# The last unit of a scan: its transposes, its residual and its tail, and the order of two activations in the prologue

## The edit

- In the last unit the transposes use bank 3 instead of the bank of OFF and ST.
- For batch 1, the product with g and the addition of x1 are done on the sum of the first seven groups, during the unit before the last, from buffers of their own (`end_g`, `end_x1`); the last group's part is scaled by rrms and g and added at the end.
- The last out projection signals tile by tile, and the matmuls of the sum of squares stand behind its second tile instead of its fourth. In the last step the residual `y_lo` waits for `y_hi` and no longer for the square, and the square waits for the residual.
- In the prologue, ACT's tanh of the channel tile stands ahead of the two exponentials of `act_scale`.

```diff
@@ bank_of
+            if un.last and job[0] == "T":
+                return 3
@@ sp_back
-                sp.wait_ge(out_ready, TB)
-            sp.dma_start(x1_b, x1_dram[:, n * TB:(n + 1) * TB, :]).then_inc(back[n], 16)
+                sp.dma_start(end_x1[:], x1_dram[:, TB:NT - 1, :]).then_inc(back[n], 16)
...
-            sp.dma_start(g_b, g_dram[:, n * TB:(n + 1) * TB, :]).then_inc(back[n], 16)
+            sp.dma_start(g_b if n == 0 else end_g[:], g_dram[:, rows_of, :]).then_inc(back[n], 16)
+        def sp_back_last(sp):
+            sp.wait_ge(out_ready, 1)
+            sp.dma_start(end_x1[:, 0, :], x1_dram[:, NT - 1, :]).then_inc(back[1], 16)
+        def pool_product(pool, n, t):
+            pool.wait_ge(op_took, (UNITS - NB if n == 0 else UNITS - NB - 1) * TB + t + 1)
+            pool.wait_ge(back[n], 32)
+            nc.gpsimd.tensor_tensor(acc[:, n * TB + t, :], acc[:, n * TB + t, :],
+                                    g_b[:, t, :] if n == 0 else end_g[:, t, :], ALU.mult).then_inc(product_ready, 1)
@@ sp_unit
+                if un.u == UNITS - NB - 1 and k == 1:
+                    sp_back(sp, 1)
+                if un.u == UNITS - NB and k == 5:
+                    sp_back_last(sp)
@@ pe_last
-            pe_op(pe, v, KC - 1, (0, 1))
-            pe_op(pe, v, KC - 1, (2, 3))
-            pe.wait_ge(took["OFF"], v.at(KC, KC - 1))
-            pe_ssq(pe, v, bank(v, ("OFF", 0, KC - 1)))
+            for t in range(TB):
+                if t == 2:
+                    pe.wait_ge(took["OFF"], v.at(KC, KC - 1))
+                    pe_ssq(pe, v, bank(v, ("OFF", 0, KC - 1)))
+                pe_op(pe, v, KC - 1, (t,), each=True)
@@ act_sq
+            if un.last and k == KC - 1:
+                act.wait_ge(y_lo_ready, un.at(KC, k))
@@ act_unit
-                    act_scale(act, *two_on, not un.scans)
+                if two_on and un.scans:
+                    act_scale(act, *two_on)
                 if tile:
                     act_tanh(act, *tile)
+                if two_on and not un.scans:
+                    act_scale(act, *two_on, True)
@@ dve_y_lo
-            dve.wait_ge(sq_ready, un.at(KC, k))
+            if un.last and k == KC - 1:
+                dve.wait_ge(y_hi_ready, un.at(KC, k))
+            else:
+                dve.wait_ge(sq_ready, un.at(KC, k))
@@ dve_unit (and likewise pool_unit, with pool_product at 2 <= k < 2 + TB)
-                if un.last and 3 <= k < 3 + TB:
-                    dve_total(dve, k - 3)
+                if un.u >= UNITS - NB and 3 <= k < 3 + TB:
+                    dve_total(dve, 1 - un.b, k - 3)
@@ dve_last
-            for t in range(TB):
-                dve_out_tile(dve, v, t)
-                if t:
-                    product(dve, nc.vector.tensor_tensor, TB + t - 1)
-                if t > 1:
-                    dve_total(dve, TB + t - 2)
-            product(dve, nc.vector.tensor_tensor, NT - 1)
-            for t in (NT - 2, NT - 1):
-                dve_total(dve, t)
+            dve.wait_ge(out_ready, NT)
+            for t in range(TB + 1):
+                if t < TB:
+                    dve.wait_ge(op_done, UNITS * KC + t)
+                    nc.vector.scalar_tensor_tensor(end_g[:, t, :], ps_o[:, t, :], rrms[:, t:t + 1], end_g[:, t, :],
+                                                   ALU.mult, ALU.mult).then_inc(op_took, 1)
                 if t:
+                    dve.wait_ge(op_took, (UNITS - 1) * TB + t)
+                    nc.vector.tensor_tensor(acc[:, TB + t - 1, :], acc[:, TB + t - 1, :], end_g[:, t - 1, :],
+                                            ALU.add).then_inc(out_ready, 1)
```

More of the change, by code:

```diff
@@ L1502, in mixer @@
         ssq = sb("s_ssq", [P, SEQ])
+        end_x1 = sb("s_end_x1", [P, TB - 1, D])
+        end_g = sb("s_end_g", [P, TB, D])
         meansq = sb("s_meansq", [P, TB])
@@ L1635, in mixer @@
         g_b = w_lo[:].rearrange("p b (h d) -> p (b h) d", d=D).bitcast(F32)
-        def ffn_b(t):
-            return g_b[:, t % TB, :]
         def sp_back(sp, n):
+            rows_of = slice(n * TB, (n + 1) * TB)
             if n == 0:
                 sp.wait_ge(w_lo_ready, UNITS * NLOAD)
-            else:
-                sp.wait_ge(out_ready, TB)
-            sp.dma_start(x1_b, x1_dram[:, n * TB:(n + 1) * TB, :]).then_inc(back[n], 16)
+            if n == 0:
+                sp.dma_start(x1_b, x1_dram[:, rows_of, :]).then_inc(back[n], 16)
+            else:
+                sp.dma_start(end_x1[:], x1_dram[:, TB:NT - 1, :]).then_inc(back[n], 16)
@@ L1647, in sp_back @@
             if n == 0:
+                sp.wait_ge(tile_ready, UNITS * NCONV)
+            else:
                 for slot in weights.g_stored:
                     sp.wait_ge(slot, 16 * NT // 4)
-                sp.wait_ge(tile_ready, UNITS * NCONV)
-            sp.dma_start(g_b, g_dram[:, n * TB:(n + 1) * TB, :]).then_inc(back[n], 16)
[L1653 to L1663, removed]
+            sp.dma_start(g_b if n == 0 else end_g[:], g_dram[:, rows_of, :]).then_inc(back[n], 16)
[7 more added lines that the diff above has]
+                                    g_b[:, t, :] if n == 0 else end_g[:, t, :], ALU.mult).then_inc(product_ready, 1)
@@ L1665, in sp_out, with dve_total @@
+        def dve_total(dve, n, t):
+            dve.wait_ge(product_ready, (t if n else TB + t) + 1)
+            dve.wait_ge(back[n], 48 if n and t == TB - 1 else 32)
+            nc.vector.tensor_tensor(acc[:, n * TB + t, :], acc[:, n * TB + t, :],
+                                    x1_b[:, t, :] if n == 0 else end_x1[:, t % (TB - 1), :], ALU.add).then_inc(out_ready, 1)
         def sp_out(sp, tiles):
             for t in tiles:
-                sp.wait_ge(out_ready, t + 1)
+                sp.wait_ge(out_ready, TB + t + 1)
@@ L1723, in sp_last @@
         def sp_last(sp):
-            sp_out(sp, range(TB))
-            sp_back(sp, 1)
-            sp_out(sp, range(TB, NT))
+            sp_out(sp, range(NT))
             sp.wait_ge(out_stored, 16 * NT)
@@ L1771, in pe_state, with pe_op @@
             mm.then_inc(done["ST"], 1)
-        def pe_op(pe, v, k, tiles):
+        def pe_op(pe, v, k, tiles, each=False):
             if tiles[0] == 0:
@@ L1781, in pe_op @@
                                   wo_lo[:, k % 2, :], k == 0, k == KC - 1)
-            if tiles[-1] == TB - 1:
+            if each or tiles[-1] == TB - 1:
                 mm.then_inc(op_done, 1)
@@ L2165, in dve_last @@
             dve_ssq(dve, v, bank(v, ("OFF", 0, KC - 1)))
-            dve_rrms(dve, v)
-            for t in range(TB):
-                dve_out_tile(dve, v, t)
-                if t:
-                    product(dve, nc.vector.tensor_tensor, TB + t - 1)
-                if t > 1:
-                    dve_total(dve, TB + t - 2)
-            product(dve, nc.vector.tensor_tensor, NT - 1)
-            for t in (NT - 2, NT - 1):
-                dve_total(dve, t)
+            dve.wait_ge(rms_ready, UNITS)
+            nc.vector.reciprocal(rrms[:], rms[:]).then_inc(rrms_ready, 1)
+            dve.wait_ge(rrms_ready, UNITS)
+            dve.wait_ge(out_ready, NT)
[4 more added lines that the diff above has]
+                                                   ALU.mult, ALU.mult).then_inc(op_took, 1)
+                if t:
+                    dve.wait_ge(op_took, (UNITS - 1) * TB + t)
+                    nc.vector.tensor_tensor(acc[:, TB + t - 1, :], acc[:, TB + t - 1, :], end_g[:, t - 1, :],
+                                            ALU.add).then_inc(out_ready, 1)
         def pool_w(pool, v, c):
@@ L2221, in pool_unit @@
                         pool_w(pool, v, c)
-                if un.last and 2 <= k < 2 + TB:
-                    product(pool, nc.gpsimd.tensor_tensor, k - 2)
+                if un.u >= UNITS - NB and 2 <= k < 2 + TB:
+                    pool_product(pool, 1 - un.b, k - 2)
         def schedule(eng, unit, end):
```

## The computation

```python
hBC = silu(causal_conv(proj_hBC, conv_w, conv_b))        # channel tiles: hid, B, C
M = einsum('bcihn,bcjhn->bcijh', Ch, Bh) * L             # L = exp(segsum(A))
Y_diag = einsum('bcijh,bcjhp->bcihp', M, hc)             # DIAG
states = einsum('bclhn,bhcl,bclhp->bchpn', Bh, decay_states, hc)   # ST
Y_off = einsum('bclhn,bchpn,bhcl->bclhp', Ch, prev_states, exp(A_cs))  # OFF
y = Y_diag + Y_off + D_res
yg = y * silu(gate)
ygr = yg * rsqrt(mean(yg * yg, over each of 8 groups) + EPS)
s = residual + (ygr * gnorm_w) @ out_proj_w.T            # out projection
g = silu(_L1_ffn_ref(xn, ...))
return x1 + s * g                                        # x1: output of layer 0
```

## The kernel as it stood

| what | value |
|---|---|
| time, median of 3 runs | 2046.75 us (2043.87 to 2047.35) |
| the profiled execution: time, span | 2046.94 us, 2045.0 us |
| busy share of the span: PE, DVE, ACT, POOL | 96%, 78%, 72%, 60% |
| chain that ended last: share of PE | 75% |
| 1870 to 1976 us (mostly the unit before the last): PE, DVE, POOL busy | 103.80, 85.19, 64.41 of 106 us |
| 1870 to 1985 us: idle of DVE ahead of its 10 carried-state products (L2081) | 14.7 us, ended by PE's OFF |
| 2001 to 2024 us (last unit): PE, DVE, ACT, POOL busy | 19.42, 18.15, 15.01, 20.10 of 23 us |
| 2034.2 to 2045 us (behind the last matmuls): DVE busy | 7.88 of 10.8 us |
| the square of y in the last step (L1933) | 0.59 us |

### Its profile

The page is one execution under the profiler, slowest core; times in us unless marked ns, Lnnn a source line. Parts: engine busy times, 40 slices in busy tenths (PEclk is TensorE's granted clock), DMA queues, the critical chain, the costliest instruction groups (busy, mean ns, idle before and its releaser), DMA issues.

```text
span 2045.0 us, 32827 instructions
## 1 busy us (share of the span) xinstructions
PE 1966.0 (96%) x10898; PEld 1579.4 (77%) x10898; DVE 1586.2 (78%) x2979; ACT 1481.9 (72%) x2970; POOL 1229.3 (60%) x848
## 2 busy tenths in 40 slices
PE   7997899998999999999999999999999999999986
PEld 6573667676888888888888888888888888888865
DVE  7766788756777878777887787878787877878777
ACT  5234766646777878787878787878787877878774
POOL 5543667644656666656666566566656656666655
PEclk9999999999999999999999999999999999999999
DMA  5513323443334243323333333333333334243433
GB/s 203 190 55 113 112 83 103 124 164 116 118 103 129 91 132 114 129 91 129 105 128 123 111 117 105 116 128 117 108 114 117 117 103 129 92 132 113 130 108 119
DMA packets 114328, 242.00 MB, mean 118 GB/s; under 512 B 23665, under 2 KB 24689, under 8 KB 113522
## 3 DMA queue, kind: packets, MB, share of 16 engines
q1 hardware_dynamic: 110322, 227.32, 34.2%
q0 software_dynamic: 3840, 12.59, 2.0%
HBM read 227.01 MB, written 12.85 MB: 117 GB/s over the span
## 4 chain that ended last, share of the span: by engine, by line
PE 75%; DVE 1%; issue 1%; ACT 1%; DMA 0%; SPq 0%; DVEq 0%; ACTq 0%
PE s_ps L72 13%; PE s_ps L74 13%; PE s_ps L73 13%; PE s_ps L1799 6%; PE s_ps_o L74 6%; PE s_ps_o L72 6%; PE s_ps_o L73 6%; PE s_ps L1769 5%; PE s_ps L1807 4%; PE s_ps L1761 3%; PE s_ps L1789 1%; PE s_ps L1747 1%; ACT s_lm L1879 0%; DMA s_wo_raw<-in_w_out 0%; PE s_ps L1753 0%
## 5 line engine op out<-in xcount | busy, mean ns | idle before, releaser
L2181 POOL TENSOR_TENSOR w_lo<-w_raw,w_hi 128x1024 fp32r<-128x1024 f32 x142 | 340.0, 2400 | 542.8 <-ACT w_hi L1861 542.8
L72 PE MATMUL s_ps<-h_hi,w_hi 128*128 128x512 f32 x1152 | 463.7, 402 | 8.0 <-DVE s_hid L2030 6.1
L74 PE MATMUL s_ps<-h_hi,w_lo 128*128 128x512 f32 x1152 | 451.1, 392 | 0.0
L73 PE MATMUL s_ps<-h_lo,w_hi 128*128 128x512 f32 x1152 | 449.4, 390 | 0.0
L2025 DVE SCALAR_TENSOR_TENSOR s_cv<-s_ps,s_par,s_cv 128x511 f32<-128x511 f32 (+2 forms) x480 | 356.0, 744 | 18.7 <-ACT s_cv L1904 12.8
L2198 POOL TENSOR_TENSOR s_lm<-s_lm,s_cbt 128x512 f32<-128x512 f32 x256 | 326.1, 1296 | 12.5 <-ACT s_lm L1886 12.5
L1879 ACT ACTIVATE s_lm<-s_rows,s_steps 128x128 f32<-128x128 f32 x1024 | 312.4, 391 | 2.2 <-PE s_ps L1799 2.2
L1904 ACT ACTIVATE s_cv<-s_ps,s_par 128x512 f32<-128x512 f32 x160 | 124.4, 778 | 227.8 <-PE s_ps L74 227.7
L72 PEld LDWEIGHTS s_ps<-h_hi,w_hi 128*128 128x128 f32 x1152 | 217.2, 189 | 54.1 <-DVE s_hid L2030 6.9
L74 PEld LDWEIGHTS s_ps<-h_hi,w_lo 128*128 128x128 f32 x1152 | 216.7, 188 | 47.6
L73 PEld LDWEIGHTS s_ps<-h_lo,w_hi 128*128 128x128 f32 x1152 | 217.6, 189 | 41.3
(11 more groups left out here) (279 smaller groups left out, 4106.6 us busy)
## 6 DMA issues: line engine op xcount, KB each, us to landing
w_raw<-in_w_in SPq DMA_DIRECT2D x144, 512.0 KB, 3.5
s_rows<-acs_dram SPq DMA_DIRECT2D x256, 256.0 KB, 4.5
s_wo_raw<-in_w_out SPq DMA_DIRECT2D x128, 256.0 KB, 3.3
w_raw<-in_gu_q SPq DMA_DIRECT2D x14, 512.0 KB, 3.5
f_d_q<-in_d_q SPq DMA_DIRECT2D x28, 256.0 KB, 2.6
f_d_w<-in_d_s SPq DMA_DIRECT2D x28, 256.0 KB, 3.5
table<-shifted SPq DMA_DIRECT2D x16, 256.0 KB, 2.9
xs<-in_x SPq DMA_DIRECT2D x8, 256.0 KB, 6.0
```

What stands on the lines that cost most here:

```text
L72: nc.tensor.matmul(dst, l_hi, r_hi, start=start, stop=False)
L73: nc.tensor.matmul(dst, l_hi, r_lo, start=False, stop=False)
L74: return nc.tensor.matmul(dst, l_lo, r_hi, start=False, stop=stop)
L2181: nc.gpsimd.tensor_tensor(w_lo[:, slot, :], w_raw[:, slot, :], w_hi[:, slot, :].bitcast(F32), ALU.subtract).then_inc(w_lo_ready, 1)
```

## Expected

TensorE was taken as the bound over the scan (96% busy). Prologue 2.8, last unit 1 and tail 3.9 us, less 0.7 us of cost, made 7.0 us faster: 2039.7 us, range 2036.5 to 2043.3.

## On the chip

Change in run time: -0.42%.

Over all runs taken side by side the kernel went from 2043.87 us (nine runs, 2042.2 to 2047.35) to 2036.10 us (nine runs, 2032.54 to 2041.44): a ratio of 0.9958, 95% interval 0.9946 to 0.9969. That is 0.42% or 8.6 us faster (6.3 to 11.0 us). The two medians alone differ by 7.77 us. Thirty more runs of the kernel before, taken beside the experiments, have a median of 2047.24 us (2038.98 to 2052.01). One run of it beyond these, at 2464.80 us, and one with the bank alone, at 3716.97 us, showed a granted clock of 0.75 and 0.86 and are left out of ratios and intervals.

A forecast was written before the change was run, and what follows sets the result against it.

The forecast's parts named there:

- The level: Whole kernel: with the summed gain of 7.0 us taken off, the time was to be 2039.7 us.
- The prologue: Prologue: tanh first starts about 2.4 us earlier, the next step gains about 0.4 us; 2.8 us expected to reach the end.
- The last unit: Last unit: a bank of its own removes OFF's 1.25 us wait, but only steps without a total gain, about 1 us.
- The tail: Behind the last matmul: fewer DVE operations, earlier sum of squares and a residual that waits less, together 3.9 us faster.
- the eight operations in place of twelve: Tail: DVE needs 7.55 us for twelve operations; eight remain, about 5.0 us, so 2.5 us less.
- the residual: Tail: the residual no longer waits for the 0.59 us square, which gives 0.5 us.
- the earlier sum of squares: Tail: the sum of squares ahead of the last two tiles lets the rescaling start about 0.9 us earlier.
- The cost: Unit before the last: four products and four totals move in; 0.7 us allowed for collisions, earlier loads among them.
- the way to slower: Moved operations stand in TensorE's way, costing 11.7 us in full and ending at about 2051 us; chance of slower 0.03.
- The premise that a total takes at most 1.20 us: Unit before the last: DVE idled 14.7 us there, so four operations of at most 1.20 us should fit.

## Looking back

### Why the forecast gain held and the forecast time did not

The change made the kernel 8.6 us faster (6.3 to 11.0), of 7.05 us forecast. The main cause is the order of two activations in the prologue: moved alone, tanh ahead of the scale's exponentials made the kernel 4.7 us faster (1.4 to 7.8), as TensorE's wait for the tile that this tanh leads to fell from 4.41 to 2.05 us. The second is the shorter tail, 3.6 us in the traces; with the tail and the moved batch alone the kernel measured 2.5 us faster (from 1.0 us slower to 5.9 us faster), which by itself does not settle it. The time of 2036.1 us still fell 0.4 us under the range of 2036.5 to 2043.3. That the gain came so near its forecast is in part luck, as terms that were too small and terms that were too large nearly cancelled.

- **The level: the step that failed.** The prediction subtracted its sum from 2046.75 us, the median of three runs, and named no spread of that level. Nine runs put it at 2043.87, 2.88 us lower, and 7.05 us less is 2036.8, inside the range. Thirty more runs of the same kernel had a median of 2047.24 us, so the level moves by more than the 0.4 us of the miss. Why it moves stays open. A part of the difference between traces stands ahead of the change: TensorE waits once for DVE's first normalised tile of the second layer, between 5.4 and 9.6 us in six traces, and all that follows starts up to 4.8 us earlier or later (480.25 to 485.09 us at the same matmul). Each of the six is one execution of another kernel, so no run shows that this wait moved the medians. A second step left a cost out:
- **The prologue: mechanism right, one term put at nothing.** Forecast were 2.8 us from shorter waits. The wait fell from 4.41 to 2.05 us and the next from 1.66 to 1.23, as forecast. But the matmuls behind the long wait, most of which the trace before showed at 0.63 us, at a granted clock of 0.63 over the stretch, now ran at 0.39 or 0.40 us and 1.00: 4.24 us at the first product with the carried state (OFF) of unit 0. With the order as before and 16 useless matmuls in the wait, they also ran at 0.39 or 0.40 us. The slow rows stood in the trace before, right behind the wait, and the prediction did not price them.
- **Part of it was given back.** TensorE waits once more for 2.48 us in unit 0. Slow matmuls followed in the traces of before, of the change and of tanh first alone, and none in those of the filled wait, of the tail alone and of the bank alone. From the first OFF to the last unit the former needed 1467.8 to 1468.4 us, the latter 1466.5 to 1466.7. So both traces with tanh first lose 1.6 to 1.9 us there, and of the three with the old order and the wait unfilled only one does, by 1.2 to 1.3 us. Counted from the last matmul ahead of the long wait to the last unit, the two traces with tanh first need 1481.8 and 1482.0 us, and the three with the old order and the wait unfilled 1484.2, 1484.3 and 1485.6: a gain of 2.2 to 3.8 us, and the forecast 2.8 lies in it. With so few traces it stays open how much of the 1.6 us of clock reaches the median.
- **The last unit: 1 us forecast, 0.57 us found.** The forecast was that DVE, with a total (an addition of x1 to a finished tile) of 1.20 us in it, sets the step. That was right: 7.66 us before, 7.65 or 7.66 after, with TensorE's wait merely moved from OFF (1.25 us) to the next tile's states, ST (1.82 us). The two steps free of a total gave 1.41 us. Missed was the 0.84 us of the first step, where the new bank of the transposes still holds the last convolved tile. With the new bank alone the time changed by nothing measurable (ratio 0.9987 to 1.0019), so this part adds little or nothing.
- **The tail: 3.9 us forecast, 3.6 us found**: 2.48 us from the eight operations in place of twelve, 0.48 us from the residual, and 0.68 us where 0.9 were forecast from the earlier sum of squares, since TensorE waited 0.43 us for POOL's last sum. The clock of that stretch was 1.00; with tail and moved batch alone it was 0.61 there and that part was lost.
- **The cost: 0.7 us allowed, 0.1 us found.** With the products and totals of the second batch moved into the unit before the last, but without the other parts, the units between took 1466.65 us, against 1466.51 and 1466.58 us without them. So nothing is seen of the 11.7 us that the prediction named as the way to slower. The premise that a total takes at most 1.20 us did not hold in every case: of the four moved totals one took 1.82 us. But TensorE shows no wait from 1850 to 1962 us in the trace of after.

How long a total takes hangs on POOL. Timeline of the kernel after, in the unit before the last: two moved totals (L1671) and the products that POOL (L1664) began with them.

```profile
1911.38 0.68 DVE L1671 TENSOR_TENSOR xs<-xs,s_end_x 128x512 f32<-128x512 f32 x1
1911.39 1.82 POOL L1664 TENSOR_TENSOR xs<-xs,s_end_g 128x512 f32<-128x512 f32 x1
...
1922.62 1.29 POOL L1664 TENSOR_TENSOR xs<-xs,s_end_g 128x512 f32<-128x512 f32 x1
1922.63 1.82 DVE L1671 TENSOR_TENSOR xs<-xs,s_end_x 128x512 f32<-128x512 f32 x1
```

In the first pair DVE began first and kept its 0.68 us, and the product took 1.82 us; in the second POOL began first and kept its 1.29 us, and the total took 1.82 us. In the last unit a total that begins while POOL is at work takes 1.20 us; in the tail, where POOL is idle, DVE does two additions in 1.28 us. The Trainium skill, page "SBUF — State Buffer", section "SBUF: two separate sides", says that DVE with two SBUF inputs and GpSimd lock a shared pair of ports against each other, and that the one that starts first keeps the pair for its whole instruction; these rows agree with it.

The table load ahead of the exponentials took 1.28 us in the kernel before (485.83 to 487.12) and the exponential started at once behind it. The Trainium skill, page "ScalarE: Activation LUTs", section "What ACT_TABLE_LOAD costs", gives about 1.28 us for the load, which agrees, and a drain of about 1.38 us besides, of which these rows show nothing.

### What to carry to other kernels

Price a wait of TensorE together with the matmuls behind it: read their durations and the granted clock, as a long wait can cost again when it is over (here 1.6 us behind 4.41 us). Ahead of a prediction in absolute time, look for waits that come before the change and differ between traces, ask how far the runs of the kernel before spread (here 2039 to 2052 us), and give the range that spread. When a job gets a buffer of its own, ask who held that buffer last, and which engine is full once the wait is gone: here TensorE's wait of 1.25 us ahead of OFF became one of 1.82 us ahead of the next tile's states.

### What the runs showed that was not expected

- Work without use in a wait paid in its own stretch: 16 matmuls of 3.79 us in all, put into the prologue's long wait, left the job behind them at 2.88 instead of 4.46 us. In the time of the kernel this is not clear of zero (ratio 0.9972 to 1.0004).
- Waits of about the same length did not always have the same price. Behind 2.48 us in unit 0, TensorE was slow in three traces and at full clock in three; behind 2.57 us in the tail of the kernel before the clock was 1.00 (2029.6 to 2034.7 us), behind 2.61 us at the same place, with the prologue's wait filled, 0.75, and behind 2.08 us with the tail and the moved batch alone 0.61. The wait's length alone does not foretell the clock, and a comparison of two single traces carries 1 to 2 us of this.
